# An attention and expert block on one core: q and k stored and loaded in the matmuls' row order, split per batch inside the main loop

## The edit

The DRAM copy of q and k gets the matmuls' row order: 9 groups of 128 rows for each batch, so each part is stored three times and a load is one DMA for q and one for k per half batch, not three and three. The split is made per batch and not per chunk: batches 0 and 1 in the setup, and batch b + 2 from step 4b of the loop on, with its projection into the shared misc_ps bank. LEAD goes from 9 to 12, and 2 bits of the search lie in the setup in place of 6. ACT issues the DMA of the maxima right after its copy to mT. The stores of the token table and of the experts' sum are cut in four and put in the loop's steps 1 to 8, the first experts' loads in steps 9 and 10.

```diff
-        qk_dram = nc.dram_tensor("qk_parts", (2, PARTS, 2, P // 2, TOKENS), BF16).ap()
+
+        qk_rows = nc.dram_tensor("qk_rows", (B, 2, PARTS * PARTS, P, S), BF16).ap()
...
-        qk_f = sb("qk_f", [P, 2, 2, CHUNK])
-        qk_rest = sb("qk_rest", [P, 2, 2, CHUNK])
-        qk_parts = sb("qk_parts_sb", [P, CHUNKS, 2, PARTS, CHUNK], BF16)
+        qk_f = sb("qk_f", [P, 2, 2, S])
+        qk_rest = sb("qk_rest", [P, 2, 2, S])
+        qk_parts = sb("qk_parts_sb", [P, 2, 2, PARTS, S], BF16)
...
-        LEAD = 9
+        LEAD = 12
         HALF_STEPS = STEPS // 2
-        BITS_SETUP = 6
-        BIT_STEPS = (2, 1, 2, 1, 2, 1, 2, 1, 1, 1, 1, 0)
+        BITS_SETUP = 2
+        BIT_STEPS = (2, 1, 2, 1, 2, 1, 2, 1, 1, 1, 1, 1)
...
+        QK_EVERY, QK_FIRST = 4, 0
+
+        def qk_at(n, s, after):
+
+            b, r = divmod(STEPS * n + s - QK_FIRST - after, QK_EVERY)
+            return b + 2 if r == 0 and 0 <= b < B - 2 else None
...
+            if qk_at(n, s, 0) is not None:
+                keys += [("qk", qk_at(n, s, 0))]
...
+            def store_part(n, i):
+                for t in range(2):
+                    rows = qk_rows[n, t].rearrange("(i j) r t -> i r j t", i=PARTS)[i] if t == 0 else \
+                        qk_rows[n, t].rearrange("(i j) r t -> j r i t", i=PARTS)[i]
+                    sp.dma_start(rows, qk_parts[:, n % 2, t, i, :].unsqueeze(1).broadcast_to([P, PARTS, S])
+                                 ).then_inc(parts_out[n % 2], 16)
+            def store_qk(n, i):
+                sp.wait_ge((part0_up, part1_up, part2_up)[i], n + 1)
+                store_part(n, i)
             def load_qk(n, half):
-                tok = slice(n * S, (n + 1) * S)
+                sp.wait_ge(parts_out[n % 2], 32 * PARTS * (n // 2 + 1))
                 heads = slice(8 * half, 8 * half + 8)
-                for i in range(PARTS):
-                    rows = slice(i * PARTS * D, (i + 1) * PARTS * D)
-                    q = qk_dram[0, i, half].rearrange("(d h) t -> d h t", d=D)[:, :, tok]
-                    sp.dma_start(q_aug[rows, n % 2, heads],
-                                 q.unsqueeze(0).broadcast_to([PARTS, D, 8, S])).then_inc(qk_in[n % 2][half], 16)
-                    k = qk_dram[1, :, half].rearrange("j (d h) t -> j d h t", d=D)[:, :, :, tok]
-                    sp.dma_start(k_aug[rows, n % 2, heads], k).then_inc(qk_in[n % 2][half], 16)
-            def load_m(n, half):
-                sp.wait_ge(misc_free, MISC[f"m{half}", n] + 1)
-                sp.dma_start(q_aug[KS:KM, n % 2, 8 * half:8 * half + 8], mT[:]).then_inc(m_in, 16)
+                for t, aug in ((0, q_aug), (1, k_aug)):
+                    rows = qk_rows[n, t].rearrange("c (a d h) t -> a c d h t", a=2, d=D)[half]
+                    sp.dma_start(aug[0:KS, n % 2, heads], rows).then_inc(qk_in[n % 2][half], 16)
...
-            for c in range(CHUNKS):
-                sp.wait_ge(part2_up, c + 1)
-                for t in range(2):
-                    sp.dma_start(qk_dram[t].rearrange("g a r t -> (a r) g t")[:, :, c * CHUNK:(c + 1) * CHUNK],
-                                 qk_parts[:, c, t]).then_inc(parts_out[c], 16)
-                if c == 0:
-                    sp.wait_ge(parts_out[0], 32)
-                    load_qk(0, 0)
-                    load_qk(0, 1)
-            load_qk(1, 0)
-            load_m(0, 0)
-            load_qk(1, 1)
-            for c in range(1, CHUNKS):
-                sp.wait_ge(parts_out[c], 32)
-            sp.wait_ge(scores_up, 1)
-            sp.dma_start(table.rearrange("(t p) r -> p t r", p=P), xn[:]).then_inc(table_out, 16)
-            sp.wait_ge(x_bias_up, 1)
-            sp.dma_start(acc.rearrange("(t p) e -> p t e", p=P), x_bias[:]).then_inc(acc_out, 16)
-            load_experts(0)
-            load_experts(1)
+            for n in range(2):
+                for i in range(PARTS):
+                    store_qk(n, i)
+                load_qk(n, 0)
+                load_qk(n, 1)
+            def store_table(i):
+                tiles = slice(CT * i, CT * i + CT)
+                sp.wait_ge(scores_up, 1)
+                sp.dma_start(table.rearrange("(t p) r -> p t r", p=P)[:, tiles], xn[:, tiles]).then_inc(table_out, 16)
+            def store_acc(i):
+                tiles = slice(CT * i, CT * i + CT)
+                sp.wait_ge(x_bias_up, 1)
+                sp.dma_start(acc.rearrange("(t p) e -> p t e", p=P)[:, tiles], x_bias[:, tiles]).then_inc(acc_out, 16)
             for n in range(B):
                 for s in range(STEPS):
+                    for i in range(PARTS):
+                        if qk_at(n, s, 1 + i) is not None:
+                            store_qk(qk_at(n, s, 1 + i), i)
                     if n + 2 < B and s in (5, 11):
                         sp.wait_ge(tr_full, STEPS * n + s + 1)
                         load_qk(n + 2, s // 6)
-                    if maxima_at(n, s, 1):
-                        load_m(*maxima_at(n, s, 1))
+                    g = STEPS * n + s
+                    if 1 <= g < 1 + CHUNKS:
+                        store_table(g - 1)
+                    elif g < 1 + 2 * CHUNKS and g > 0:
+                        store_acc(g - 1 - CHUNKS)
+                    elif g in (1 + 2 * CHUNKS, 2 + 2 * CHUNKS):
+                        load_experts(g - 1 - 2 * CHUNKS)
...
-            def last_part(c):
-                pool.wait_ge(part1_up, c + 1)
-                pool.tensor_tensor(qk_parts[:, c, :, 2], qk_rest[:, c % 2], qk_parts[:, c, :, 1],
+            def last_part(n):
+                pool.wait_ge(part1_up, n + 1)
+                pool.tensor_tensor(qk_parts[:, n % 2, :, 2], qk_rest[:, n % 2], qk_parts[:, n % 2, :, 1],
                                    ALU.subtract).then_inc(part2_up, 1)
-            for c in range(CHUNKS):
-                last_part(c)
+            last_part(1)
...
+                    if qk_at(n, s, 2) is not None:
+                        last_part(qk_at(n, s, 2))
...
-            def take_qk(c):
-                act.wait_ge(qk_ps, 2 * c + 1)
-                if c == 0:
-                    act.wait_ge(w_in, 80)
-                    act.wait_ge(bq_up, 1)
-                if c >= 2:
-                    act.wait_ge(rest_up, c - 1)
-                act.activation(qk_f[:, c % 2, 0], tr_ps[0][:], ACT.Identity, bias=bq_scaled[:],
+            def scale_q(n, ps):
+                act.activation(qk_f[:, n % 2, 0], ps, ACT.Identity, bias=bq_scaled[:],
                                scale=INV_SQRT_D).then_inc(q_f_up, 1)
-                act.wait_ge(qk_ps, 2 * c + 2)
-                act.activation(qk_f[:, c % 2, 1], tr_ps[1][:], ACT.Identity, bias=bqk_sb[:, 1:2]).then_inc(k_f_up, 1)
-            def first_part(c):
-                act.wait_ge(k_f_up, c + 1)
-                act.wait_ge(q_f_up, c + 1)
-                act.activation(qk_parts[:, c, :, 0], qk_f[:, c % 2], ACT.Copy).then_inc(part0_up, 1)
-            def second_part(c):
-                act.wait_ge(rest_up, c + 1)
-                act.activation(qk_parts[:, c, :, 1], qk_rest[:, c % 2], ACT.Copy).then_inc(part1_up, 1)
+            def take_k(n, ps):
+                return act.activation(qk_f[:, n % 2, 1], ps, ACT.Identity, bias=bqk_sb[:, 1:2]).then_inc(k_f_up, 1)
+            def first_part(n):
+                act.wait_ge(q_f_up, n + 1)
+                if n < 2:
+                    act.wait_ge(k_f_up, n + 1)
+                else:
+                    act.wait_ge(misc_free, MISC["qk", n] + 1)
+                if n >= 2:
+                    act.wait_ge(parts_out[n % 2], 32 * PARTS * (n // 2))
+                act.activation(qk_parts[:, n % 2, :, 0], qk_f[:, n % 2], ACT.Copy).then_inc(part0_up, 1)
+            def second_part(n):
+                act.wait_ge(rest_up, n + 1)
+                act.activation(qk_parts[:, n % 2, :, 1], qk_rest[:, n % 2], ACT.Copy).then_inc(part1_up, 1)
             take_xT(0)
+            act.wait_ge(qk_ps, 1)
+            act.wait_ge(w_in, 80)
+            act.wait_ge(bq_up, 1)
+            scale_q(0, tr_ps[0][:, 0:S])
+            first_part(0)
             take_xT(1)
-            take_qk(0)
-            first_part(0)
+            second_part(0)
+            act.wait_ge(qk_ps, 3)
+            scale_q(1, pv_ps[:, 0:S])
+            take_k(1, pv_ps[:, S:2 * S])
+            first_part(1)
             take_xT(2)
+            second_part(1)
             take_xT(3)
...
+                    act.wait_ge(misc_free, MISC[key] + 1)
+                    act.dma_start(q_aug[KS:KM, i % 2, 8 * half:8 * half + 8], mT[:]).then_inc(m_in, 16)
...
+                elif what == "qk":
+                    act.wait_ge(misc_full, MISC[key] + 1)
+                    scale_q(i, misc_ps[:, 0:S])
+                    act.activation(qk_f[:, i % 2, 1], misc_ps[:, S:2 * S], ACT.Identity,
+                                   bias=bqk_sb[:, 1:2]).then_inc(misc_free, 1)
...
+                    if qk_at(n, s, 0) is not None:
```

(108 more changed lines are left out.)

## The computation

```python
xn = (x - mean) / sqrt(var + 1e-5)                       # x: (8, 256, 128)
# attention: 16 heads, d = 8
q, k, v = split(xn @ W1 + b1)                            # per head
w = softmax(causal(q @ k.T / sqrt(d)))                   # (8, 16, 256, 256)
attn = (w @ v) @ Wp + bp
# experts: capacity 512 of 2048 tokens each
scores = softmax(xt @ wg)                                # (2048, 8)
top_scores, sel = top_k(scores.T, 512)
routed = xt[sel] * top_scores                            # (8, 512, 128)
h = silu(routed @ w1) * (routed @ w3)                    # hidden 256
ffn = zeros.at[sel].add(h @ w2)
return x + attn + ffn
```

## Where the time went without the edit

| | before |
|---|---|
| median time | 295.11 us |
| profiled execution's span | 293.8 us |
| PE busy (weight loads apart) | 205.2 us (70%) |
| DVE busy | 192.1 us (65%) |
| POOL busy | 150.4 us (51%) |
| ACT busy | 111.1 us (38%) |
| chain that ended last | PE 35%, DMA 17%, SP's queue 16%, DVE 15% |
| of it, the DMA of the row maxima (`q_aug<-mT`) | 11% |
| packets of the DMA, bytes | 44027, 26.31 MB |

### Its profile

One profiled execution on the slowest core, in us unless ns is written; L12 is line 12 of the kernel. 1 busy time (PEld: TensorE's weight loads), 2 busy tenths in 40 slices (PEclk: granted clock), 3 DMA queues, 4 the chain that ended last, 5 costly groups with the idle time before them and its releaser, 6 DMA issues.

```text
span 293.8 us, 4641 instructions
## 1 busy us (share of the span) xinstructions
PE 205.2 (70%) x1625; PEld 128.4 (44%) x1625; DVE 192.1 (65%) x524; ACT 111.1 (38%) x205; POOL 150.4 (51%) x183
## 2 busy tenths in 40 slices
PE   0876142637179495698797899588949995979760
PEld 0652020224145263456455566365635663736430
DVE  4977869938367895287475768637745686248543
ACT  1156510012033334155245455244522552435640
POOL 5730518002012428147747879758783698391620
PEclk9999855555556879599599999979996999779995
DMA  6003229226820213213634745435554254031247
GB/s 185 20 0 116 64 67 320 78 65 201 247 64 26 61 33 94 66 43 64 127 52 112 92 110 91 92 88 92 88 116 73 59 105 87 20 28 12 20 99 206
DMA packets 44027, 26.31 MB, mean 90 GB/s; under 512 B 2436, under 2 KB 43492, under 8 KB 44004
## 3 DMA queue, kind: packets, MB, share of 16 engines
q1 hardware_dynamic: 38371, 21.69, 24.7%
q0 software_dynamic: 5632, 4.33, 13.6%
HBM read 17.31 MB, written 8.45 MB: 88 GB/s over the span
## 4 chain that ended last, share of the span: by engine, by line
PE 35%; DMA 17%; SPq 16%; DVE 15%; issue 8%; POOL 4%; ACT 3%; POOLq 1%; DVEq 0%; ACTq 0%
DMA q_aug<-mT 11%; PE pv_ps L1108 4%; SPq L334 4%; SPq L337 4%; PE gate_ps L1145 4%; PE tr_ps L1086 3%; DVE row_m L841 3%; PE misc_ps L1155 3%; PE up_ps L1147 3%; PE nat_ps L1068 3%; SPq L323 2%; PE nat_ps L1064 2%; DMA xg<-token_table,tok_index 2%; DMA sums<-expert_sum 2%; PE pv_ps L1112 2%
## 5 line engine op out<-in xcount | busy, mean ns | idle before, releaser
L495 POOL TENSOR_SCALAR_AFFINE_SELECT probs<-probs 128x256 f32<-128x256 f32 (+1 forms) x84 | 52.8, 629 | 82.6 <-ACT probs L601 82.3
L841 DVE TENSOR_REDUCE row_m<-nat_ps 128x2 f32<-128x512 f32 (+1 forms) x96 | 64.7, 685 | 38.7 <-PE nat_ps L1068 31.1
L601 ACT ACTIVATE probs<-tr_ps 128x512 f32<-128x512 f32 x96 | 57.1, 597 | 84.5 <-PE tr_ps L1086 55.0
L486 POOL DMA_INDIRECT expert_sum<-y_sb,tok_index x32 | 51.7, 1615 | 13.7 <-ACT y_sb L574 6.9
L1086 PE MATMUL tr_ps<-q_aug,k_aug 75*128 75x256 bf16 x128 | 28.2, 308 | 23.8 <-DMA q_aug<-mT 23.5
L474 POOL DMA_INDIRECT xg<-token_table,tok_index x32 | 31.1, 973 | 6.0 <-issue 4.6
L1068 PE MATMUL nat_ps<-k_aug,q_aug 72*128 72x256 bf16 x128 | 29.6, 319 | 0.0
L1108 PE MATMUL pv_ps<-probs,v_aug 128*32 128x256 f32 x256 | 24.2, 455 | 0.4 <-DVE probs L902 0.3
L1086 PEld LDWEIGHTS tr_ps<-q_aug,k_aug 75*128 75x128 bf16 x128 | 11.9, 107 | 27.8 <-DMA q_aug<-mT 25.4
L1064 PE MATMUL nat_ps<-causal,ident 128*128 128x256 bf16 x64 | 20.0, 312 | 0.0
L994 PE MATMUL up_ps<-count,same 128*128 128x1 bf16 x30 | 5.7, 191 | 20.1 <-DVE cmp L714 20.0
(11 more groups left out here) (149 smaller groups left out, 384.1 us busy)
## 6 DMA issues: line engine op xcount, KB each, us to landing
q_aug<-qk_parts SPq DMA_DIRECT2D x48, 96.0 KB
k_aug<-qk_parts SPq DMA_DIRECT2D x48, 96.0 KB
qk_parts<-qk_parts_sb SPq DMA_DIRECT2D x8, 384.0 KB, 4.9
w_sb<-w SPq DMA_DIRECT2D x24, 128.0 KB
token_table<-xn SPq DMA_DIRECT2D x1, 1088.0 KB, 8.3
x_nat<-x SPq DMA_DIRECT2D x4, 256.0 KB, 3.9
expert_sum<-x_bias SPq DMA_DIRECT2D x1, 1024.0 KB, 9.8
xg<-token_table,tok_index POOLq DMA_INDIRECT x32, 4.1
```

Of the source, the lines that this page charges most:

```text
L486: pool.indirect_dma_start(out=acc[:, :], out_offset=bass.IndirectOffsetOnAxis(ap=tok_index[:, e, s:s + 1], axis=0), in_=y_sb[:, e % 2, s, ...
L495: pool.affine_select(out=v, in_=v, compare_op=ALU.is_ge, fill=0.0, base=0, pattern=[[0, heads], [1, P]], channel_multiplier=-1).then_inc(p ...
L601: act.activation(probs[:, s % 6, :], tr_ps[s % 2][:], ACT.Exp).then_inc(exp_up, 1)
L841: dve.tensor_reduce(dst, nat_ps[v % 2][:].rearrange("p (h k) -> p h k", h=heads), AX_X, ALU.max).then_inc(nat_max, 1)
```

## Measured

Run time went up by 4.4%.

The changed kernel takes 307.84 us (median of 4 runs, 307.28 to 308.80) against 294.60 us of the kernel before beside it: a ratio of 1.044, with a 95% interval of 1.037 to 1.051. It is slower.

A forecast was written before the change was run, and what follows sets the result against it. The prediction took the setup with the first half batch, and PE's waits for the maxima in the loop, as what counts: 295 - 17 - 13 + 4 + 3 = 272 us. It predicted 271 us, range 257 to 288.

The forecast's parts named there:

- The step that failed: Loop from 81 us on: half of PE's waits for the maxima's DMA and parts would go, 13 us gained.
- The projections: Six projections of q and k added on PE, about 0.7 us each, 4 us in all.
- The first half batch: Setup to seventh transposed unit: earlier natural scores, lead steps and ready maxima bring it near 64 us, 17 us gained.
- The rival named: Loop's first 24 steps: tripled stores, table and loads collide, ACT's issues delay exps; near 300 us; slower by over 1%: 0.07.
- ACT's issues: On the path: ACT's issues of the maxima's DMA and the small split operations add 3 us.

## Looking back

### Why the prediction was wrong

**The main cause.** DVE finds each query's maximum and splits it in three parts; PE then turns (transposes) the parts into a PSUM bank that several stages share. The lead is how many steps the scores for the maxima run ahead of the transposed scores that use them. A lead of 12 put the turn into steps 0 and 6 of each batch. In step 0 it stands right behind the attention's output in the same bank, which DVE empties only after the split and another maximum. PE, which takes its matmuls in order, waited there for DVE 15.4 us in 7 times, a wait that the kernel before did not have, and ran at half its clock for some 3 us behind each. (In step 6 it waited 7.9 us for the split's parts; it was 8.0 us before the change, so this is no new cost.) With the turn alone moved to steps 1 and 7, one number in the schedule, the kernel took 280.5 us in place of 307.8, and 4% less than the kernel before beside it. Filling the waits with matmuls of constants, nothing else changed, took it to 291.1 us and raised the mean granted clock from 0.795 to 0.881. So both parts of the cost are shown, the waits and the clock they cost.

**The step that failed** is the one that counted a gain of 13 us from the loop's waits. It was right that the maxima's DMA would no longer be waited for: 23.5 us over the whole span before, and none after. It was wrong that other waits would take the place of only part of it: in steps 24 to 95 the 13.1 us for the DMA went and 13.2 us for the attention's output came, and with the clock behind them the stretch grew by 9.9 us. The step asked how many steps lie between the turn and its use, and not which step the turn lands in and what stands there. The split and turn follow from the lead by a remainder modulo 6: 9 gave steps 3 and 9, which hold neither the attention's output in the shared bank nor its reading; 12 gave 0 and 6. That could have been read from the schedule, which lists the shared bank's uses by step, and the price of such a wait estimated from the one for the split's parts in the profile of before, 8.0 us in 5 times. Once the turn is moved, the steps 24 to 95 take 148.4 us against 160.1 before, a gain of 11.8: near the forecast term.

But the longer lead earned little of that gain, where the step gave it all to the lead. With the lead set back to 9 and all else of the change kept, the same steps took 149.6 us and the whole kernel 276.5 us. Before the change, seven of PE's eight waits for the maxima's DMA stood behind an issue 1.3 to 7.4 us after the maxima had been copied; with the issue from ACT every one came within 0.05 us of the copy, and PE waited 3.3 us in all at the same lead. The delay was in the issue, and no longer lead was needed to hide it. Whether the issue from ACT or the other order of DMAs on SyncE took the delay away is not told apart.

**The projections** were the second miss. They were priced at 0.7 us each, from a setup row of 2.78 us for four matmul instructions; but the trace lists two instructions for each float32 matmul, so that row was q and k of 512 columns, and half of it, 1.4 us, goes to a batch. That row was a slow one, too: the later ones of its kind took 1.9 to 2.0 us, about 1 us for a batch at full clock. The larger part of the miss is the clock: in the loop's first steps it was at half (granted 0.50) and the projections took 2.1 us each, 12 us for six. PE waited another 3.6 us for the shared bank ahead of them. With the projections alone moved to the setup the kernel took 295.9 us, 11.9 less; with the turn out of the way as well, they cost 9.1 us (281.2 to 272.1).

**The first half batch** came out near its forecast, in part by luck. 17 us were forecast by the seventh transposed unit (the matmuls of transposed scores in one step; the seventh is the first of the second half batch), and 14.3 came. All of that was there at the first transposed unit, at 48.2 us where 52 was forecast: batch 0's q and k reached the natural scores at 30.8 us, not 38.2, and the twelve lead steps took 17.5 us, not 23. The six steps behind it took 18.4 us where 12 was forecast, as long as before (18.3): the wait for the maxima's DMA, 6.0 us, was gone, but two projections (4.1 us) and longer waits for the search on DVE (4.0 us, from 2.5) stood in its place. One part too short and one too long nearly cancelled.

**The rival named**, tripled stores and loads colliding in the first 24 steps, gave about the right time (300 us) for a wrong reason. The DMA moved 32.6 MB and not 26.3, the first 24 steps did grow from 57.7 to 73.0 us, and yet PE's view of waits shows none for q and k; and with the same stores and loads, but the turn moved and the projections in the setup, 272.1 us were reached. The stores were not undone by themselves, and what ACT's issues cost on the path, which the forecast put at 3 us with the small operations of the split, was not measured either.

Two smaller things stay open: why a lead of 9 is some 4 us faster than one of 11 or than the later turn under 12, and how the clock's cost splits exactly from the waits', since both the later turn and the fillers change both.

### What to carry to other kernels

When a lead or an offset in a software pipeline is changed, list which step each dependent stage lands in, and which shared bank and which engine's backlog it meets there, before counting what the longer lead hides; and look first whether the wait to be hidden is the transfer or a late issue. A wait of PE can cost itself and the clock behind it: here the turn's waits fell by 19.5 us with the later turn (23.3 to 3.8), and the time by 27.4. And before pricing by a row, check what it counts, two instructions for each float32 matmul here, and at what clock the work will run where it goes.

### What the runs showed of the hardware

In the changed kernel PE's clock fell behind a wait of 2.67 us: it was full until 217 us, then 0.63 and 0.51 in the next two slices of 2 us, and full again. In the two slices before, PE had been busy for 0.98 and 0.35 us. All seven waits for the attention's output, 1.76 to 2.69 us long, have a slice at 0.50 or 0.51 behind them. The Trainium skill's page "TensorE: Matmul & The Clock Gate", Part 1, says of this that "the default state is throttled, and activity releases the throttle"; the trace agrees, most plainly in the run in which idle waits were filled with matmuls of constants: the granted clock of steps 24 to 95 rose from 0.89 to 0.98, and the kernel was 16.8 us faster for 140 added matmuls. In the slices from 217 to 223 us the engine's busy share is full at either level of the clock, so a rise in PE's busy time (205.2 to 223.2 us here) has to be read beside the granted clock before it is taken for work.
